# Value projection as three float32r products on split operands, with GpSimd making the parts

**Profile.** One profiled execution on the slowest core, in us unless ns is written; L12 is line 12 of the kernel. 1 busy time (PEld: TensorE's weight loads), 2 busy tenths in 40 slices (PEclk: granted clock), 3 DMA queues, 4 the chain that ended last, 5 costly groups with the idle time before them and its releaser, 6 DMA issues.

```text
span 411.7 us, 12816 instructions
## 1 busy us (share of the span) xinstructions
PE 387.0 (94%) x4323; PEld 355.3 (86%) x4324; DVE 294.1 (71%) x830; ACT 238.3 (58%) x520; POOL 169.6 (41%) x198
## 2 busy tenths in 40 slices
PE   6799999999999989998989999999999999999991
PEld 6688888888888867888989999999999999999991
DVE  5558887777788887588666578685959559578660
ACT  3387766655665643657545476665748447476450
POOL 4252311111111112217655656665654566546733
PEclk9899999999999999999999999999999999999997
DMA  7982111111111011157555136364462712223122
GB/s 206 372 309 64 43 40 41 41 41 53 38 52 40 28 29 53 54 159 202 154 143 143 40 52 205 83 154 143 125 164 48 246 31 43 44 33 52 44 39 25
DMA packets 33031, 39.91 MB, mean 97 GB/s; under 512 B 6684, under 2 KB 29160, under 8 KB 32872
## 3 DMA queue, kind: packets, MB, share of 16 engines
q1 hardware_dynamic: 23904, 29.04, 21.8%
q0 software_dynamic: 8448, 10.16, 13.7%
q10 hardware_dynamic: 648, 0.31, 0.3%
HBM read 31.03 MB, written 10.03 MB: 100 GB/s over the span
## 4 chain that ended last, share of the span: by engine, by line
PE 52%; DVE 15%; issue 14%; DMA 6%; POOL 6%; ACT 2%; POOLq 1%; SPq 0%; DVEq 0%
PE ps L689 6%; PE ps L692 5%; PE ps L693 5%; PE ps L662 5%; PE ps L667 5%; PE ps L663 5%; DMA out<-yw,put_idx 5%; DVE negmax L1013 5%; PE ps L497 2%; PE ps L503 2%; PE ps L488 2%; PE ps L678 2%; PE ps L714 2%; PE ps L470 2%; PE ps L464 2%
## 5 line engine op out<-in xcount | busy, mean ns | idle before, releaser
L921 ACT ACTIVATE h_chunk<-ps,bias_now 128x256 f32<-128x256 f32 x160 | 73.0, 474 | 87.2 <-PE ps L667 56.8
L1549 POOL DMA_INDIRECT out<-yw,put_idx x44 | 75.8, 1723 | 31.3 <-issue 24.3
L689 PE MATMUL ps<-w_hi,hT_lo 128*128 128x256 f32 x280 | 81.2, 290 | 0.9 <-DVE hT_lo L1426 0.3
L692 PE MATMUL ps<-w_lo,hT_hi 128*128 128x256 f32 x280 | 78.1, 279 | 0.0
L693 PE MATMUL ps<-w_hi,hT_hi 128*128 128x256 f32 x280 | 78.1, 279 | 0.0
L662 PE MATMUL ps<-xT_hi,w_hi 128*128 128x256 f32 x240 | 62.2, 282 | 0.1
L663 PE MATMUL ps<-xT_hi,w_lo 128*128 128x256 f32 x240 | 61.5, 279 | 0.0
L1426 DVE TENSOR_TENSOR hT_lo<-h_chunk,hT_hi 128x512 fp32r<-128x512 f32 x80 | 55.4, 693 | 2.7
L689 PEld LDWEIGHTS ps<-w_hi,hT_lo 128*128 128x128 f32 x280 | 52.5, 188 | 3.2 <-DVE hT_lo L1426 2.9
L840 ACT ACTIVATE pT<-ps 128x512 f32<-128x512 f32 x64 | 33.0, 602 | 35.7 <-PE ps L503 35.7
L692 PEld LDWEIGHTS ps<-w_lo,hT_hi 128*128 128x128 f32 x280 | 52.7, 188 | 0.0
(11 more groups left out here) (198 smaller groups left out, 726.8 us busy)
## 6 DMA issues: line engine op xcount, KB each, us to landing
w_raw<-in_L_ffn_W SPq DMA_DIRECT2D x18, 1024.0 KB, 5.8
ctxT<-in_ctx SPq DMA_DIRECT2D x16, 128.0 KB, 2.4
out<-x SPq DMA_DIRECT2D x16, 128.0 KB, 1.7
token_table<-xn SPq DMA_DIRECT2D x16, 128.0 KB, 1.7
x_all<-in_x SPq DMA_DIRECT2D x1, 1536.0 KB, 9.8
b_bc<-in_L_ffn_b SPq DMA_DIRECT2D x1, 1024.0 KB, 14.8
out<-yw,put_idx POOLq DMA_INDIRECT x44, 3.9
rows<-token_table,get_idx POOLq DMA_INDIRECT x40
```

Of the source, the lines that this page charges most:

```text
L689: m = pe.matmul(y, h_lo_f, w2_hi[par][:, f, :], start=(f == 0), stop=False)
L692: pe.matmul(y, h_hi_f, w2_lo[par][:, f, :], start=False, stop=False)
L921: act.activation(h_chunk[:, f % 4, :], ps[:, HB[f % 4], 0:ITEM], ACT.Gelu_apprx_tanh, bias=bias_now[par][:, f:f + 1]).then_inc(h_act, 1)
L1549: pool.indirect_dma_start(out_rows, bass.IndirectOffsetOnAxis(put_idx[:, half:half + 1], 0), yw[half][:], None, bounds_check=N - 1, oob_is ...
```

**Starting point.**

| what | value |
|---|---|
| time, median of 3 runs | 413.52 us (412.89 to 414.77) |
| the profiled execution: its time, its span | 414.05 us, 411.7 us |
| granted TensorE clock, share of full speed | 0.99 |
| TensorE matmul busy | 387.0 us (94%) |
| VectorE busy | 294.1 us (71%) |
| ScalarE busy | 238.3 us (58%) |
| GpSimd busy | 169.6 us (41%) |
| value projection at the end of the attention: last matmul starts | 152.2 us |
| load of the value weights: issued, and from issue to landing | 2.84 us, 5.0 us |
| first value projection on TensorE starts | 9.71 us |
| TensorE then waits for batch 1's normalised x until | 12.91 us (idle 1.21 us) |

**Computes.**

```python
qh = split_heads(layernorm(x) @ wq + bq)
kh = split_heads(ctx @ wk + bk)
vh = split_heads(ctx @ wv + bv)            # the value projection
probs = softmax(qh @ kh.T / 4)
x = x + merge_heads(probs @ vh)
gate = softmax(layernorm(x) @ Wg + bg)     # top 2 of 8, renormalised to combine_w
x = x + sum_e gelu(layernorm(x) @ W1[e] + b1[e]) @ W2[e] * combine_w[e]
```

**Patch.** High and low parts of the value weights are made once, and those of the context per batch, by two GpSimd instructions each: a copy rounded to float32r, and a subtraction. They lie in a buffer that the experts use only later. The value projection then runs six float32r matmuls (three products for each of two 128-row halves) in place of two float32 ones. GpSimd splits the context of batch b+2 in the step of b, behind the inverse root of the second layer norm; the parts of the first two batches and of the weights are made in the prologue, between the inverse roots of the first layer norm.

```diff
+        wv_hi, wv_lo = hT_lo[:, 0:DC, :], hT_lo[:, DC:2 * DC, :]
+        ctx_hi, ctx_lo = ([hT_lo[:, j + i, :].rearrange("p (c s) -> p c s", c=DC) for i in range(2)]
+                          for j in (2 * DC, 2 * DC + 2))
...
-            def project_v(slot):
+            def project_v(b, par):
+                pe.wait_ge(ctx_parts, (b + 1) * 2)
                 for c in range(DC):
-                    m = pe.matmul(ps[:, B_VK, 0:D], ctxT[slot][:, c, :], wv_sb[:, c, :],
-                                  start=(c == 0), stop=(c == DC - 1))
+                    pe.matmul(ps[:, B_VK, 0:D], ctx_hi[par][:, c, :], wv_lo[:, c, :], start=(c == 0), stop=False)
+                    pe.matmul(ps[:, B_VK, 0:D], ctx_hi[par][:, c, :], wv_hi[:, c, :], start=False, stop=False)
+                    m = pe.matmul(ps[:, B_VK, 0:D], ctx_lo[par][:, c, :], wv_hi[:, c, :],
+                                  start=False, stop=(c == DC - 1))
                 m.then_inc(v_ps, 1)
...
             pe.wait_ge(wv_in, 32)
-            project_v(0)
+            pe.wait_ge(wv_parts, 2)
+            project_v(0, 0)
...
+            def split_ctx(b, slot, loads, par):
+
+                wait_alone(pool, ctx_s[slot], loads * 16)
+                if not (isinstance(b, int) and b < 2):
+                    wait_alone(pool, v_ps, b - 1)
+                pool.tensor_copy(ctx_hi[par], ctxT[slot][:]).then_inc(ctx_parts, 1)
+                pool.wait_ge(ctx_parts, b * 2 + 1)
+                pool.tensor_tensor(ctx_lo[par], ctxT[slot][:], ctx_hi[par].bitcast(F32), ALU.subtract
+                                   ).then_inc(ctx_parts, 1)
...
                     pool.tensor_tensor(rstd2[:], vare2[:], minus_half[:, 0, :], ALU.pow).then_inc(rstd2_s, 1)
+                    if not (last and u >= U - 2):
+                        split_ctx(q * U + u + 2, (u + 2) % U, q + 1 + (u + 2) // U, u % 2)
...
             ln1_rstd(0)
+            split_ctx(0, 0, 1, 0)
+            pool.wait_ge(wv_in, 32)
+            pool.tensor_copy(wv_hi, wv_sb[:]).then_inc(wv_parts, 1)
+            pool.wait_ge(wv_parts, 1)
+            pool.tensor_tensor(wv_lo, wv_sb[:], wv_hi.bitcast(F32), ALU.subtract).then_inc(wv_parts, 1)
             ln1_rstd(1)
+            split_ctx(1, 1, 1, 1)
             ln1_rstd(2)
```

More of the change, by code:

```diff
@@ L238, in build_xattn_moe @@
         q_sb = sem("q_in_sbuf")
+        wv_parts = sem("value_weights_split")
+        ctx_parts = sem("ctx_split")
         k_ps = sem("k_in_psum")
@@ L573, in body @@
                         pe.wait_ge(exp_s, b * NG + 2)
-                        project_v((u + 1) % U)
+                        project_v(b + 1, 1 - par)
                     if more2:
```

**Effect.** The kernel now needs 2.6% more time.

The changed kernel takes 424.44 us (median of 4 runs, 422.92 to 426.14) against 413.2 us (411.2 to 414.77) for the kernel before: a ratio of 1.0264, with a 95% interval of 1.022 to 1.0308. It is 11 us slower, outside the range that was given. Its profiled execution took 423.04 us, with a span of 421.3 us at a granted clock of 0.988.

A forecast was written before the change was run, and what follows sets the result against it. The prediction took TensorE and VectorE to run the attention steps at nearly the same pace, with about six steps paced by TensorE. 413.5 - 1.6 + 0.6 gave about 412.5 us; it predicted 412.6, within 410.4 to 415.4.

The forecast's parts named there:

- the range that was given: For the whole kernel's time: 410.4 to 415.4 us, around a predicted 412.6 us.
- 3.80 us of idle time: GpSimd's idle time before the value bias in an attention step, said to hold the two new instructions.
- 413.5 - 1.6 + 0.6: Kernel time in us: 413.5, less 1.6 gained in attention steps, plus 0.6 of prologue delay; about 412.5.
- 1.3 us forecast: Attention step: GpSimd's subtraction about 0.73 us and its copy less, about 1.3 us together by estimate.
- the strongest way to the other side: GpSimd's traffic costs VectorE 0.3 us in some ten steps, prologue split 1 us late: about 416 us; slower by over 0.5%: 0.21.
- 0.27 us a step: Value projection in each attention step: TensorE time falls from 0.97 to 0.70 us, 0.27 us removed.
- the six steps said to be paced by TensorE: Attention steps, the first group's and one in each later group, where the shorter projection was to save time: 6 x 0.27 us.
- the 1.6 us forecast: Gain in the attention steps from the shorter value projection: 6 x 0.27 = 1.6 us.
- The split of the value weights: Prologue: weights land at 7.84 us, splitting takes about 2.6 us, ending near 10.5, just ahead of the inverse root at 10.72.
- The allowance of 0.6 us: Prologue: delay allowed as the first projection moves from 9.71 to about 10.5 us, into a wait that lasted to 12.91.

**Why the prediction was wrong.**

**The main cause.** GpSimd's two new instructions of each attention step run while VectorE does router work and weight splits, and VectorE's instructions that meet the second of them, a subtraction, are held until it is done. In the kernel before, with only GpSimd's splits added and nothing reading them, the fourteen steps from the second batch's transpose of its row maxima to the sixteenth's took 134.27 us instead of 128.37, and the kernel 422.04 us, 1.92% more (1.5 to 2.34%), where the change as a whole cost 2.64%. With the same instructions moved to where VectorE takes maxima out of PSUM, the changed kernel's steps took 128.40 us and the kernel 415.77 us instead of 424.44. In the trace a router instruction of 0.18 us took 0.72 and ended 0.05 us behind GpSimd's subtraction of 0.73 us.

The Trainium skill, page "SBUF — State Buffer", section "Who interferes with whom", has the rule: VectorE and GpSimd share a pair of SBUF ports, held for a whole instruction, and a VectorE instruction with two SBUF inputs, or in a two-port mode, contends for it with a GpSimd instruction that reads SBUF, while a reduction on this chip never does. The traces agree on the two-input instructions, of which one grew from 0.18 to 0.72 us, and on the row maxima beside GpSimd, a reduction (0.68 us each in all kernels). A cast and a float16 scalar instruction were held too (0.17 to 0.51 and 0.25 to 0.79 us); the traces don't show in which mode they ran.

**The step that failed: work in GpSimd's idle time was priced at nothing.** The prediction checked that the two instructions fit into 3.80 us of idle time on GpSimd, and its sum, 413.5 - 1.6 + 0.6, has no term for what they do to VectorE in each step. They fit, and their length was about right (1.3 us forecast; 0.40 + 0.73 measured). But idle time on one engine says nothing of what the other engines do at that moment. The chosen slot lay on VectorE's router work, which the prediction itself had found to set the pace. It named such a cost as the strongest way to the other side, at 0.3 us in ten steps, and so priced at 3 us what was 5.9 us: 0.3 to 0.6 us in twelve of the fourteen steps, with GpSimd's work alone.

**Not seen: the parts arrive just in time.** The prediction has no term for a wait for the parts, which GpSimd splits two batches ahead. GpSimd's step, though, runs behind the layer norm of its batch, when TensorE is already in the next batch's step, and TensorE's projection waited for the subtraction of that very moment, by 1.28 us in one step. Splitting a batch earlier at the same place took these waits away and gave back 1.8 us (135.54 to 133.78), 0.34 of it in a last step that no longer had a split; TensorE then waited for VectorE's row maxima instead. Of the 7.2 us that these fourteen steps lost (135.54 against 128.37; a second pair of profiles gave the same 7.2), GpSimd's work alone thus makes 5.9, and the late parts the other 1.3 to 1.4.

**The shorter product: over-sized, and off the path.** Forecast was 0.27 us a step, from six matmuls at 0.117 us each against 0.97 us. Measured from the first matmul of the value projection to the first of the keys, the six took 0.81 us (117.95 to 118.76): the pace of 0.117 us was read in the middle of a long run of such matmuls, and the first of these six took 0.23 us, the others 0.11 to 0.12. The float32 product in turn took 0.94 to 0.97 us in most steps, but 0.86 to 0.90 in five. So about 0.16 us was saved in most steps, and 0.04 to 0.11 in those five. And the six steps said to be paced by TensorE, the first group's and one in each later group, gave back next to nothing of the 1.6 us forecast: with GpSimd's work moved beside the row maxima the fourteen steps lasted 128.40 us against 128.37. Two steps of the first group together were 0.14 us shorter, and another 0.20 us longer, as VectorE's residual there took 0.63 us instead of 0.42 beside GpSimd's copy; the others differ by 0.01 us at most. In the later groups' steps TensorE's wait for the row maxima grew instead, from 0.24 to 0.34 us in one of them: VectorE set their pace, and TensorE was just close behind.

**The prologue.** The split of the value weights was put at 10.5 us, from their landing at 7.84; it took 1.95 us instead of the 2.6 forecast, but began at 8.87 and ended at 10.82, because GpSimd also waited for the router weights. In one profile of the changed kernel the second batch's transpose still came 0.4 us earlier than before, in another it came 2.05 us later, with GpSimd's inverse root kept waiting 1.1 us behind the split. The allowance of 0.6 us lies between the two.

**Open.** The experts took 2.8 us longer than before in one pair of profiles and 0.7 us in the other; with the split behind the value bias they took 1.4 us longer, and that kernel is 0.54% slower than before (0.18 to 0.89%) though its attention is not. The experts' instructions are the same. One thing differs in the traces. In all four profiles with the six float32r matmuls TensorE's granted clock fell to 0.50 of full speed, the lower of its two levels (1.2 and 2.4 GHz), for three to four us in an expert item, from 220 to 223 us in the first profile of the changed kernel. It fell soon after TensorE had waited 1.92 to 2.40 us for gathered token rows. In the three profiles with the float32 product the longest such wait was 1.40 to 1.43 us, and no two us between 160 and 385 us were under 0.99. By the granted shares each fall cost about 1.7 us (an estimate: 0.84, 0.50, 0.50, 0.50 and 0.95 in the five us from 219). That isn't the whole, as with GpSimd's work alone the experts took 1.4 us longer without such a fall. Why the waits for the rows were longer was not found. The experts are no part of the 7.2 us.

**What to carry to other kernels.**

Before work goes into an engine's idle time, look at what its neighbour runs in that stretch: a 0.73 us GpSimd subtraction beside VectorE's two-input instructions cost 0.3 to 0.6 us per step, and nothing beside its reductions out of PSUM. Follow the waits of a step to see in whose step a producer that is meant to work two batches ahead really runs. And an engine with hardly a gap may merely be close behind another: shortening its work gains nothing until the other gets shorter too.

**What the runs showed of the hardware that was not expected.**

The hold works in both directions and can alternate: where VectorE's two subtractions of 1.22 us each and GpSimd's of 0.73 us began within 0.02 us of each other, they took 2.88 us (2.35 alone) and 1.78 us. VectorE's first took 1.21 us and its second 1.74, so GpSimd waited for the first, and the second for GpSimd. A reduction that reads SBUF wasn't held either: one of 128x64 values, begun within 0.01 us of GpSimd's subtraction, took 0.21 us as before, and the subtraction its usual 0.72; the cast right behind it was held. A float32 scalar instruction with per-row operands, which met chiefly GpSimd's copy, lost just 0.05 us (0.41 to 0.46).
